# The first product of a feed-forward layer with its sides swapped, logits as products of their own

### What does this kernel compute?

```python
x = x + _L0_xattn_ref(_layernorm(x), ctx_512, Wq, Wkv, Wo)
x = x + _L0_ffn_ref(_layernorm(x), Ws1, Ws2, W1, W2, Wr)

def _L0_ffn_ref(x, Ws1, Ws2, W1, W2, Wr):        # xf: tokens x 256
    out_shared = _sq_relu(xf @ Ws1) @ Ws2        # Ws1 256 x 128, Ws2 128 x 256
    logits = xf @ Wr                             # Wr 256 x 8
    top_vals, top_idx = jax.lax.top_k(logits, TOP_K)
    rw = jax.nn.softmax(top_vals)
    prob = jnp.trunc(jnp.einsum('tk,tke->te', rw, onehot))
    ...                                          # routed experts, weighted by prob
    return out_shared + out_routed

_sq_relu = lambda h: jnp.square(jax.nn.relu(h))
```

### Which lines change?

Before, `ynT` was the stationary side and `w1r` the moving one: for each of the two token tiles two products of 136 columns gave rows of relu input and logits together. ACT took the relu of the rows, PE transposed them (two transposes, into `M0`), and ACT squared them from `M0` into `hT`. After, Ws1 is the stationary side and `ynT` moves: two products of 256 columns give the hidden layer transposed. The logits come from four products of their own, with a block of `ynT` stationary and the 8 columns of Wr moving. ACT takes the relu into `hr` and squares from `hr` into `hT`; the transposes are gone, and with them the wait for `M0` before them. The end of the program, behind the pipeline, is put in order to match.

```diff
@@ @@
         yb = sb("yb", [P, 4, 2, D])
         yn = sb("yn", [P, 1, D])
         ynT = sb("ynT", [P, 2, S])
-        hr = sb("hr", [P, 2, F])
+
+        hr = sb("hr", [P, S])
         hT = sb("hT", [P, S])
         ost = sb("ost", [P, 2, 2, D])
         logits = sb("logits", [P, NT, NE])
@@ @@
 
             def relu(f):
                 act.wait_ge(h_done, f.at(1, 1))
-                nc.scalar.activation(hr[:, :, :], M1[:, 0:2 * (F + NE)].rearrange("p (j f) -> p j f", j=2)[:, :, 0:F],
-                                     ACT.Relu).then_inc(hr_ready, 1)
+                nc.scalar.activation(hr[:, :], M1[:, 0:S], ACT.Relu).then_inc(hr_ready, 1)
 
             def logits_copied(f):
                 act.wait_ge(h_done, f.at(1, 1))
                 nc.scalar.activation(logits[:, bass.ds(f.index() * 2, 2), :],
-                                     M1[:, 0:2 * (F + NE)].rearrange("p (j f) -> p j f", j=2)[:, :, F:F + NE],
-                                     ACT.Copy).then_inc(logits_ready, 1)
+                                     M1[:, S:S + 2 * NE].rearrange("p (j e) -> p j e", j=2), ACT.Copy).then_inc(logits_ready, 1)
 
             def squares(f):
-                act.wait_ge(hT_done, f.at(1, 1))
-                nc.scalar.activation(hT[:, :], M0[:, 0:S], ACT.Square).then_inc(hT_ready, 1)
+                act.wait_ge(hr_ready, f.at(1, 1))
+                if (f - 1).exists:
+                    act.wait_ge(ffn_done, (f - 1).at(1, 1))
+                nc.scalar.activation(hT[:, :], hr[:, :], ACT.Square).then_inc(hT_ready, 1)
 
             for dst, src in ((wq[:, :, :], wq_d), (ident[:, :], ident_d)):
                 act.dma_start(dst, src).then_inc(query_consts_in, DMA)
@@ @@
                 pe.wait_ge(y_ready, f.at(1, 1))
                 transposes(M1, yb[:, f.k % 4, :, :], yT_done)
 
-            def relu_rows(f):
+            def hidden_layer(f):
+
                 pe.wait_ge(ynT_ready, f.at(1, 1))
-                project(M1, ynT, w1r, h_done)
-
-            def relu_transposed(f):
-                pe.wait_ge(hr_ready, f.at(1, 1))
+                for k in range(2):
+                    nc.tensor.matmul(M1[:, 0:S], w1r[:, k, 0:F], ynT[:, k, :], start=(k == 0), stop=(k == 1))
                 for t in range(2):
-                    last = nc.tensor.transpose(M0[:, t * P:(t + 1) * P], hr[:, t, :], ident[:, :])
-                last.then_inc(hT_done, 1)
+                    for k in range(2):
+                        last = nc.tensor.matmul(M1[:, S + t * NE:S + (t + 1) * NE], ynT[:, k, t * P:(t + 1) * P],
+                                                w1r[:, k, F:F + NE], start=(k == 0), stop=(k == 1))
+                last.then_inc(h_done, 1)
 
             def second_product(g):
                 pe.wait_ge(hT_ready, g.at(1, 1))
@@ @@
                 if c.exists and not opening(c):
                     scores(c, 0)
                 if g.exists:
+                    if f.exists:
+                        pe.wait_ge(y_ready, f.at(1, 1))
                     second_product(g)
                 if m.exists:
                     pe.wait_ge(max_ready, m.at(4, 3))
@@ @@
                 if opening(c):
                     key_products(EARLY + 5)
                 if f.exists:
-                    relu_rows(f)
+                    hidden_layer(f)
                 if m.exists:
                     if a.exists:
                         pe.wait_ge(max_ready, a.at(4, 2))
@@ @@
                     values_projected(m)
                 if c.exists:
                     values(c, 4)
-                if f.exists:
-                    if d.exists:
-                        pe.wait_ge(y_ready, d.at(1, 1))
-                    else:
-                        pe.wait_ge(out_ready, g.at(2, 2))
-                    relu_transposed(f)
                 if c.exists:
                     values(c, 5)
 
```

More of the change, by code:

```diff
@@ L264, in build @@
         h_done, hr_ready, logits_ready = sem("h_done"), sem("hr_ready"), sem("logits_ready")
-        hT_done, hT_ready = sem("hT_done"), sem("hT_ready")
+        hT_ready = sem("hT_ready")
         ffn_done, out_ready = sem("ffn_done"), sem("out_ready")
@@ L729, in _ @@
                         act.wait_ge(g_h, t * NE + (e + 1))
-                        nc.scalar.activation(hr[:, 0, :], M1[:, 0:P], ACT.Relu).then_inc(g_relu, 1)
+                        nc.scalar.activation(hr[:, 0:P], M1[:, 0:P], ACT.Relu).then_inc(g_relu, 1)
                         act.wait_ge(g_relu, t * NE + (e + 1))
-                        nc.scalar.activation(hT[:, 0:P], hr[:, 0, :], ACT.Square).then_inc(g_hT, 1)
+                        nc.scalar.activation(hT[:, 0:P], hr[:, 0:P], ACT.Square).then_inc(g_hT, 1)
         @block.vector
@@ L1357, in _ @@
             second_product(d - 2)
-            relu_rows(d - 1)
+            hidden_layer(d - 1)
             pe.wait_ge(v_copied, NB)
@@ L1361, in _ @@
             keep_warm(3, psS[0])
+            attention(d, psA)
             pe.wait_ge(out_ready, 2 * (NB - 2))
-            relu_transposed(d - 1)
-            attention(d, psA)
             second_product(d - 1)
             pe.wait_ge(logits_ready, NB - 1)
+            pe.wait_ge(hr_ready, NB - 1)
             y_transposed(d)
             keep_warm(3, psS[0])
-            relu_rows(d)
-            keep_warm(2, psS[0])
+            hidden_layer(d)
+            keep_warm(4, psS[0])
             pe.wait_ge(out_ready, 2 * (NB - 1))
-            relu_transposed(d)
-            keep_warm(2, psS[0])
             second_product(d)
```

### Where does the old version spend its time?

One profiled execution on the slowest core, in us unless ns is written; L12 is line 12 of the kernel. 1 busy time (PEld: TensorE's weight loads), 2 busy tenths in 40 slices (PEclk: granted clock), 3 DMA queues, 4 the chain that ended last, 5 costly groups with the idle time before them and its releaser, 6 DMA issues.

```text
span 421.2 us, 14560 instructions
## 1 busy us (share of the span) xinstructions
PE 399.4 (95%) x4330; PEld 343.3 (82%) x4330; DVE 378.4 (90%) x889; ACT 333.6 (79%) x691; POOL 274.9 (65%) x429
## 2 busy tenths in 40 slices
PE   8767899999999999999999999999999999998993
PEld 4445788898898888888888888889988898886772
DVE  6856899999999999999999999999999999987677
ACT  1548878988888888898888888888888888888841
POOL 5573878888886677666666667766666666733311
PEclk9999999999999999999999999999999999999998
DMA  8674788867776666666655566666665566554001
GB/s 276 181 159 99 183 188 204 197 171 153 174 196 169 158 166 165 162 154 151 149 129 135 137 159 161 166 159 154 150 133 134 138 148 160 138 143 99 27 26 50
DMA packets 131908, 63.20 MB, mean 150 GB/s; under 512 B 39808, under 2 KB 131296, under 8 KB 131872
## 3 DMA queue, kind: packets, MB, share of 16 engines
q1 hardware_dynamic: 130576, 61.08, 58.9%
q10 hardware_dynamic: 1296, 1.68, 1.2%
HBM read 35.04 MB, written 24.81 MB: 142 GB/s over the span
## 4 chain that ended last, share of the span: by engine, by line
PE 85%; DVE 5%; ACT 3%; DMA 3%; issue 2%; SPq 1%; DVEq 0%; ACTq 0%
PE M L1149 20%; PE M L1161 12%; PE psO L1108 12%; PE M L1140 9%; PE psS L1089 9%; PE psA L1120 8%; PE M L1197 6%; PE M L1191 2%; PE psA L1133 2%; PE psA L1134 2%; PE psA L1127 2%; DMA zw<-in_z 2%; ACT ph L587 1%; DMA qst<-mh 1%; ACT psS L589 1%
## 5 line engine op out<-in xcount | busy, mean ns | idle before, releaser
L871 DVE TENSOR_TENSOR pl<-psS,ph 128x512 f16<-128x512 f32 x192 | 120.9, 643 | 17.9 <-ACT psS L589 15.8
L587 ACT ACTIVATE ph<-psS,sscale 128x512 f16<-128x512 f32 x192 | 123.8, 645 | 2.1 <-PE psS L1089 2.0
L589 ACT ACTIVATE psS<-psS,sscale 128x512 f32<-128x512 f32 x192 | 118.5, 617 | 0.0
L880 DVE TENSOR_REDUCE nm<-psA 128x8 f32<-128x616 f32 x126 | 97.8, 776 | 6.4 <-PE psA L1120 5.9
L504 POOL TENSOR_TENSOR kbd<-kth,headmask 128x616 f16<-128x616 f32 (+1 forms) x64 | 76.6, 1218 | 7.3 <-ACT kth L574 4.3
L1108 PE MATMUL psO<-vh,ph 128*128 128x34 f16 (+1 forms) x704 | 73.1, 178 | 0.6 <-DVE pl L871 0.5
L1108 PE MATMUL psO<-vh,pl 128*128 128x34 f16 (+1 forms) x704 | 72.5, 177 | 0.0
L1108 PE MATMUL psO<-vl,ph 128*128 128x34 f16 (+1 forms) x704 | 72.5, 177 | 0.0
L484 POOL TENSOR_TENSOR vm<-vf,vmask 128x336 f32<-128x336 f32 x32 | 24.3, 759 | 66.7 <-ACT vf L611 66.3
L1089 PE MATMUL psS<-qst,kst 128*128 128x256 f16 x352 | 64.0, 271 | 2.2 <-DMA qst<-mh 2.2
L1108 PEld LDWEIGHTS psO<-vh,ph 128*128 128x128 f16 x704 | 61.0, 96 | 4.2 <-DVE pl L871 1.2
(11 more groups left out here) (134 smaller groups left out, 796.4 us busy)
## 6 DMA issues: line engine op xcount, KB each, us to landing
qst<-qt_scratch SPq DMA_DIRECT2D x32, 288.0 KB, 3.6
X<-in_x SPq DMA_DIRECT2D x32, 256.0 KB, 3.9
qt_scratch<-qh SPq DMA_DIRECT2D x64, 128.0 KB, 1.9
out<-ost SPq DMA_DIRECT2D x32, 256.0 KB, 2.8
qst<-qt_scratch SPq DMA_DIRECT2D x32, 240.0 KB, 4.2
qt_scratch<-ql SPq DMA_DIRECT2D x32, 128.0 KB, 1.8
zc<-in_zz SPq DMA_DIRECT2D x32, 90.0 KB, 3.5
qst<-mh SPq DMA_DIRECT2D x32, 88.0 KB, 2.7
```

The costliest lines, as they stand in the source:

```text
L587: nc.scalar.activation(ph[:, e, 0:n, :], src, ACT.Exp, scale=sscale[:, 0:1])
L589: nc.scalar.activation(src, src, ACT.Exp, scale=sscale[:, 0:1]).then_inc(ph_ready, 1)
L871: nc.vector.tensor_tensor(pl[:, e, 0:n, :], psS[e][:, 0:n * S].rearrange("p (n q) -> p n q", n=n), ph[:, e, 0:n, :], ALU.subtract).then_in ...
L880: nc.vector.tensor_reduce(nm[:, t, 8 * h:8 * h + 8].rearrange("p (g h) -> p g h", g=2), src, AX.X, ALU.max, negate=True).then_inc(max_read ...
```

### How fast was the old version?

| | |
|---|---|
| time, median of 3 | 425.02 us (424.14 to 425.76) |
| profiled execution, its own time | 423.05 us |
| its span | 421.2 us |
| PE busy | 399.4 us (95%), 4330 matmul passes |
| PEld busy | 343.3 us (82%) |
| DVE busy | 378.4 us (90%) |
| ACT busy | 333.6 us (79%) |
| POOL busy | 274.9 us (65%) |
| PE, from 250 to 300 us of the span | 49.94 us busy of 50.00 |
| DVE, ACT in the same stretch | 47.26 us, 42.98 us |
| chain that ended last | PE 85%, DVE 5%, ACT 3%, DMA 3% |

### What was expected?

TensorE's own time per step was taken as the bound: 1.75 us added against 1.25 removed, 0.5 us more, about 16 us over 32 steps, less about 1 us at the end, giving 440 us, range 428 to 446.

### What happened to the run time?

The edit cost 5.7% of the run time.

The changed kernel takes 448.67 us, the median of 4 runs (448.38 to 448.86), against 424.58 us for the kernel before. The ratio is 1.057, with a 95% interval of 1.054 to 1.060: slower by 24.1 us.

A forecast was written before the change was run, and what follows sets the result against it.

The forecast's parts named there:

- the forecast 15: Whole kernel: about 16 us more over 32 steps, about 1 us returned at the end, giving 440 us.
- TensorE never stops: Steady part, 250 to 300 us: TensorE busy 49.94 of 50.00 us, so only its own time per step counts, 32 times.
- the loads set the price of the logits passes: Eight logits passes of 8 columns can't hide their fp32 block loads, about 110 ns each: 0.88 us a step.
- New work of 1.75 us a step: TensorE, each step: four passes of 256 columns at 0.87 us plus eight logits loads at 0.88 us.
- the credit for the two transposes: TensorE, each step: removing the two transposes, 251.97 to 252.21, counted as 0.24 us saved.
- may add a little: ScalarE: relu starts some 0.7 us later; the copy of v behind it delays the next step's maxima; no size given.
- The 1 us given back at the end: End of the kernel: one round trip less returns about 1 us.
- the sum that the prediction used: TensorE, each step: 1.75 us added against 1.25 us removed, 0.5 us more, about 16 us over 32 steps.

### Why was the prediction wrong?

The main cause of the measured loss is the logits as products of their own: eight passes of TensorE in every batch that move only 8 columns each, but each with a 128 x 128 fp32 block to load first. They take 0.81 us of a step on the engine that sets the pace, and delay the pass behind them by 0.08 us. With them left out the kernel took 422.8 us instead of 448.7 us, so they account for 25.8 us, more than the 24.1 us by which the change made it slower. That the loss was 24 us and not the forecast 15 has another cause: the two transposes that were taken out had been free.

Point by point:

- That TensorE never stops, so that its own work alone decides, held before the change and not after it. TensorE was busy for 49.94 of 50.00 us before and for 49.51 of 50.00 us after, and its starts show that in each step it now waits some 0.25 us for a copy by ScalarE.
- That the loads set the price of the logits passes held. The prediction worked with eight loads of about 0.11 us, worked out from loads of one and of 128 columns; from the second pass on, loads and passes came every 0.112 us. With 64 columns instead of 8 in each the kernel took 447.9 us, so the columns are hidden under the load. The fp16 value passes with equally large stationary blocks came every 0.026 us. The same page, in "Weight-path perf modes — Fast Weight Load (FWL) and DoubleRow", says that the fast load is on for 128 weights of a type that isn't fp32; 0.112 us for fp32 and 0.026 us for fp16 fit that, though no run here shows by itself which kind of load was used.
- New work of 1.75 us a step for hidden layer and logits was forecast, 1.76 us measured from start to start. That they agree so closely is luck. The four passes of 256 columns took 0.95 us, not 0.87 us, because the load of the first starts only 0.02 us ahead of it, behind short fp16 passes, and the second follows after 0.30 us instead of 0.216 us. The logits passes took 0.81 us, not 0.88 us, because the first one's load hides behind the hidden layer; the time comes back as 0.08 us in the values' projection, which follows them.
- The step that failed is the credit for the two transposes, 0.24 us of every step. It was entered as time saved because TensorE never stops. But the stretch from the values' projection to the next row maxima took 1.33 us with the transposes and 1.36 us without them. That stretch is held by a second chain: TensorE projects the values, ScalarE copies them in 0.45 us, and the maxima need the tile back. The transposes stood in the shadow of that copy, which before the change ended only 0.10 us ahead of the maxima. In 30 of 32 steps TensorE's next load now sits idle until the copy is done, where it did in two before. With two transposes put back at that place the kernel took 448.3 us, no longer than without them; with the logits left out as well as the transposes the stretch was still 1.32 us. The stretch was forecast 0.24 us shorter and came out 0.03 us longer: 32 x 0.27 us is 8.6 us, nearly all of the 8.7 us between the forecast 440 us and 448.7 us.
- The prediction named the copy of v as what "may add a little", but by another way: a relu that starts late behind the last logits. ScalarE did sit idle for the logits (0.45 us ahead of relu in one step), but then was ready for the copy of v early and waited 0.21 us more for the projection itself. What was short was the work behind the projection, not the relu ahead of it.
- The 1 us given back at the end came from no row, and as a net gain it isn't seen: both kernels take 13.1 us from the start of the last attention product to the end. The last batch's logits passes lie in that stretch, so a shorter round trip may have been used up by them; no run took it apart. The time from which the forecast started, 425.0 us where 424.6 us was measured in the end, is off by 0.4 us the other way.

How much the order matters is shown by the same products in another one. With the projection of the values moved ahead of the logits passes, so that these cover ScalarE's copy, the kernel took 438.0 us; 13.5 us slower than before, not 24.1. There every piece counts as busy time, and the sum that the prediction used comes out nearly right: 0.94 + 0.80 - 1.01 - 0.24 is 0.49 us a step, and the steps grew by 0.45 us.

In the kernel without logits the transposes' 0.24 us went into two waits: 0.15 us for VectorE ahead of the last six value passes, and 0.09 us for ScalarE's copy ahead of the maxima. The copy is what sets the end of the stretch there too, since the maxima follow it after 0.05 us. It took 0.49 us there instead of 0.45 us; why stays open.

### What carries over to other kernels?

Price a small product by its loads: a fp32 product with a stationary block of 128 columns, two passes, costs its two loads, some 0.22 us here, whether it moves 8 columns or 64. So narrow columns are better appended to a product whose stationary block is loaded anyway, which is what the kernel before did. An engine that is busy all the time can still have work that is free: before crediting a removed piece, look for the wait that stands behind it and what else runs from the same release, as here from the projection through ScalarE's copy to the tile's next use. The room is the distance from the copy's end to the tile's next use, less the 0.05 us by which that use follows where it does wait: before the change 0.10 us less 0.05 us. Where such a chain is found, put the dear work into its shadow: the order alone was worth 10.7 us.

### What did the runs show of the hardware?

- A row of passes with few columns also slows what comes behind it. The first product of the values' projection (two passes) came 0.38 us before the second behind the logits passes, and 0.30 us with the logits left out or moved away. The load of its first pass started 0.028 us ahead of the pass behind the 8-column passes, and 0.21 us ahead with the logits left out; with 64-column passes in front it was 0.056 us. The delay was 0.083, 0 and 0.056 us: what was missing to the 0.112 us between loads.
- Busy shares hide short waits on TensorE. It showed as busy 49.51 of 50.00 us after the change, though each step had some 0.25 us of waiting for the copy, about 1.0 us in its four steps, twice what shows as idle: the modelled length of the last value pass (0.17 us at a pace of 0.026 us) covers most of such a gap. Only starts show it.
